# Three chunks instead of two projected per weight piece at the start of an adaLN + linear attention + top-2 MoE kernel, with later loads of x, another summing of wmod's second part and one scatter moved ahead of six casts

**Profiler page.** How to read it: one execution, slowest core, us unless ns; L and a number is a source line. 1 busy time by engine, 2 the same in 40 slices (tenths; PEclk the granted TensorE clock), 3 DMA queues, 4 the chain that set the end, 5 groups by cost and what they waited for, 6 DMA issues and landing times.

```text
span 1450.8 us, 23516 instructions; the slowest of 8 cores (1414.2 to 1450.8 us)
## 1 busy us (share of the span) xinstructions
PE 1258.2 (87%) x7554; PEld 615.6 (42%) x7554; DVE 670.7 (46%) x1744; ACT 436.3 (30%) x860; POOL 529.2 (36%) x566
## 2 busy tenths in 40 slices
PE   1677888499999999999972899999999998999996
PEld 1233433144444444444441444544443444444443
DVE  1334255366667766666656433323332333323331
ACT  1245332255555555455530111111111111111110
POOL 3000102022211112222202576666656665666651
PEclk9998898799999999999996899999998999999999
DMA  9996993748999998887698699528974886266222
GB/s 195 162 167 110 155 157 81 102 67 119 123 130 131 122 136 123 128 130 115 103 166 157 124 169 281 80 37 240 217 155 101 218 235 108 38 179 133 41 35 44
DMA packets 70518, 192.70 MB, mean 133 GB/s; under 512 B 41821, under 2 KB 42205, under 8 KB 59008
## 3 DMA queue, kind: packets, MB, share of 16 engines
q0 software_dynamic: 64640, 171.89, 68.9%
q1 hardware_dynamic: 5760, 19.31, 4.9%
HBM read 576.22 MB, written 76.09 MB: 450 GB/s over the span
## 4 chain that ended last, share of the span: by engine, by line
PE 72%; DMA 9%; DVE 9%; issue 6%; ACT 2%; POOL 1%; DVEq 1%; another core or an unknown queue 0%; ACTq 0%; POOLq 0%
PE R L1126 18%; PE R L624 16%; PE SB L1149 9%; PE SA L1149 9%; PE R L694 7%; PE T L588 4%; DMA mst<-wmod 4%; DMA xrows<-row,posi 3%; PE O L588 2%; DVE sg L1462 1%; DVE U L1452 1%; PE O L640 1%; DVE kd L1621 1%; DMA wo<-w2t 1%; DMA wv<-w2b,widx 1%
## 5 line engine op out<-in xcount | busy, mean ns | idle before, releaser
L1408 ACT ACTIVATE he<-R 128x512 bf16<-128x512 f32 x156 | 91.3, 597 | 549.1 <-PE R L1126 365.0
L467 POOL DMA_INDIRECT xrows<-row,posi x28 | 28.2, 1009 | 384.5 <-DVE posi L1603 341.2
L1126 PE MATMUL R<-wqk,hT 128*128 128x512 bf16 x672 | 161.7, 385 | 5.6 <-DVE hT L1477 3.3
L1126 PE MATMUL R<-wg,hT 128*128 128x512 bf16 x576 | 143.2, 390 | 6.1 <-issue 5.9
L1477 DVE TENSOR_SCALAR hT<-T,modc 128x128 bf16<-128x128 bf16 x424 | 111.5, 334 | 70.4 <-PE T L588 52.1
L1953 DVE SCALAR_TENSOR_TENSOR yb<-SA,gate,gbc 128x512 f32<-128x512 f32 x39 | 29.3, 750 | 232.8 <-PE SB L1149 147.4
L1149 PE MATMUL SA<-wv,heT 128*128 128x512 bf16 x336 | 127.6, 380 | 1.9 <-DVE heT L1946 1.5
L1149 PE MATMUL SB<-wv,heT 128*128 128x512 bf16 x336 | 127.4, 379 | 0.0
L624 PE MATMUL R<-wv,hT 128*128 128x512 bf16 x448 | 105.7, 384 | 21.9 <-DVE kd L1621 21.9
L694 PE MATMUL R<-wo,ogT 128*128 128x512 bf16 x496 | 117.1, 386 | 4.4 <-DVE ogT L1575 3.3
L1946 DVE COPY heT<-O 128x1024 bf16<-128x1024 bf16 x78 | 53.0, 689 | 136.6 <-remote 80.0
(11 more groups left out here) (313 smaller groups left out, 1954.6 us busy)
## 6 DMA issues: line engine op xcount, KB each, us to landing
w1b<-w1t POOLq DMA_DIRECT2D x48, 512.0 KB, 23.0
w2b<-w2m POOLq DMA_DIRECT2D x24, 512.0 KB, 15.4
xring<-x SPq DMA_DIRECT2D x18, 512.0 KB, 20.3
y<-xring SPq DMA_DIRECT2D x16, 512.0 KB, 7.6
mst<-wmod POOLq DMA_DIRECT2D x8, 768.0 KB, 13.4
mst<-wmod POOLq DMA_DIRECT2D x8, 512.0 KB, 26.0
wqk<-WqkT POOLq DMA_DIRECT2D x4, 1024.0 KB, 52.2
wv<-WvT POOLq DMA_DIRECT2D x4, 1024.0 KB, 76.2
```

Source lines behind the costliest of these rows:

```text
L1126: mm = pe.matmul(R[(4 * s + j) % 3], hT2[s % 2][:, k * 128:(k + 1) * 128], w1q[q][:, w0:w0 + 512], start=(k == 0), stop=(k == 7))
L1408: act.activation(out=he[s % 2][:, j * 512:(j + 1) * 512], in_=R[(4 * s + j) % 3], func=AF.Gelu).then_inc(a_he, 1)
```

**Starting point.**

| | us |
|---|---|
| device time, median of 3 runs | 1468.01 (1466.96 to 1473.92) |
| the profiled execution, span of its slowest core (first to last instruction) | 1450.8 |
| spans of the 8 cores in it | 1414.2 to 1450.8 |
| median less that span, taken as what lies around it | 17.2 |
| first value projection of chunk 0 on PE | at 76.65 |
| step i = 3 of the loop on PE | 233.90 to 304.43 |
| step i = 4 on PE | 304.43 to 343.90 |

**Task.**

```python
mod = silu(c) @ wmod                       # six vectors of 1024: sa, ca, ga, sb, cb, gb
ga, gb = sign * max(|.|, 0.25)
h = layernorm(x) * (1 + ca) + sa
q, k, v = h @ Wq.T, h @ Wk.T, h @ Wv.T     # 4 heads, 256 key and 512 value channels each
g = log_sigmoid(h @ Wgk1.T @ Wgk2.T + b) / 32          # decay per key channel
S_t = diag(exp(g_t)) S_{t-1} + k_t v_t^T ; o_t = q_t^T S_t
x = x + ga * ((rmsnorm(o) * silu(h @ Wg.T)) @ Wout.T)
h2 = layernorm(x) * (1 + cb) + sb
x = x + gb * moe(h2)                       # 8 experts, top 2, 1024 -> 2048 -> 1024, gelu
```

**Patch.**

- Chunk 2 joins chunks 0 and 1: `early_values` and `early_gate` do three projections per weight piece, and chunk 2's two query projections stand among the gates, its two key projections among the early heads. Its values go into the tile `sg`, its gates into `sgx`, which is slot 2 of `xring`; `x(2)` is therefore loaded a second time for the residual. Chunk 3 moves up in the same way, on its own tile `hTt`.
- SP loads `x(2)` after the sixth wmod piece has landed and `x(3)` after the last wqk piece; before, both were issued at once. The zero rows (1 MB to DRAM) move from the start to step 11 of the stores.
- wmod's second part: each piece writes its own 24 columns to a free bank, and DVE adds them to `modc` in SBUF (`mod_add`, eight times 128 x 24). There are four buffers instead of three. `wout_piece` goes in the order 0, 3, 1, 2, with other waits.
- The output projections of chunk 1 read its gated output from `kd[0]` and `qe` (`evict_og1`) and not from `ogT`.
- In step 3, POOL issues `scatter_rows(0)` ahead of the six casts.
- `h2T` of chunks 0 and 1 is written by ACT (`evict_h2` there, eight activations with a scale and a bias per partition) and not by DVE, from banks OB[0] and OB[1].
- ACT loads its silu table once for the 12 early gates, where it did so for 4 + 4 + 4.

The diff, cut to its core:

```diff
@@ SP
-                for c in range(1, 4):
-                    load_x(c, c)
-                sp.wait_ge(p_z, 1)
-                for t in range(2):
-                    sp.dma_start(out=y_d[N + t * 128:N + (t + 1) * 128, :], in_=gbc).then_inc(d_dump, 16)
+                load_x(1, 1)
+                sp.wait_ge(d_m1[5], 16)
+                load_x(2, 2)
+                sp.wait_ge(d_wqk[3], 16)
+                load_x(3, 3)
...
                 store_y(0)
+                sp.wait_ge(t_Tog, 6)
+                load_x(2, 2)
                 store_y(1)
@@ POOL
                 for k in range(8):
-                    if k >= 3:
-                        g.wait_ge(t_m2, k - 2)
+                    if k == 3:
+                        g.wait_ge(t_g, 11)
+                    elif k > 3:
+                        g.wait_ge(t_m2, 5 if k == 7 else k - 3)
...
-                g.wait_ge(t_g, 8)
+                g.wait_ge(t_g, 12)
                 wout_piece(0)
+                g.wait_ge(t_m2, 7)
+                wout_piece(3)
                 g.wait_ge(t_o, 8)
                 g.wait_ge(t_m2, 8)
-                for j in range(1, 4):
-                    wout_piece(j)
+                wout_piece(1)
+                wout_piece(2)
...
+                    if i == 3:
+                        scatter_rows(0)
...
                     precast(3 + (i - 3) * 6, 9 + (i - 3) * 6)
-                    if i == 3:
-                        scatter_rows(0)
                     scatter_rows(Rr)
@@ PE
-                def mod2_piece(k):
-                    if k == 0:
-                        pe.matmul(OB[1][:, 16:40], identb, zcols[:, 0:24], start=True, stop=False)
+                def mod2_piece(k, bank):
...
-                        mm = pe.matmul(OB[1][:, 16 + cc:17 + cc], mst2[k % 3][:, cc * 128:(cc + 1) * 128],
-                                       siluc[:, k:k + 1], start=False, stop=(k == 7 and cc == 23))
+                        mm = pe.matmul(bank[:, cc:cc + 1], mst2[b][:, cc * 128:(cc + 1) * 128],
+                                       siluc[:, k:k + 1], start=True, stop=True)
...
-                    project(R[n % 3], wv, h, hTs[c]).then_inc(t_v, 1)
+                    project(R[n % 3], wv, h, hTs[c] if c < 2 else hT).then_inc(t_v, 1)
...
-                for n in range(4):
-                    early_gate(n)
-                early_head(0)
-                early_head(1)
-                for n in range(4, 8):
-                    early_gate(n)
+                for h in range(NH):
+                    pe.wait_ge(d_wg[h], 16)
+                    early_gate(h, 0)
+                    if h == 3:
+                        pe.wait_ge(v_U, 8)
+                        mod2_piece(0, SB)
+                    early_gate(h, 1)
+                    early_gate(h, 2)
+                    if h == 0:
+                        pe.wait_ge(v_am, 2)
+                        project(OB[0], wqk, 0, hT).then_inc(t_q, 1)
...
                     if i == 3:
-                        pe.wait_ge(v_h2T, 1)
-                        pe.wait_ge(v_gbc, 2)
+                        pe.wait_ge(a_h2T, 1)
                         pe.wait_ge(d_rt, 16)
-                        route(OB[1][:, 0:8])
+                        route(OB[0][:, 0:8])
@@ ACT
+                def evict_h2(c):
+                    act.wait_ge(t_Th, c + 1)
+                    if c > 0:
+                        act.wait_ge(t_rt, c)
+                    for k in range(8):
+                        mm = act.activation(out=h2T[:, k * 128:(k + 1) * 128],
+                                            in_=Th2[c][:, k * 128:(k + 1) * 128], func=AF.Identity,
+                                            scale=modc[:, 32 + k:33 + k], bias=modc[:, 24 + k:25 + k])
+                    mm.then_inc(a_h2T, 1)
@@ DVE
+                def mod_add(k, bank):
+                    ve.wait_ge(t_m2, k + 1)
+                    if k == 0:
+                        ve.tensor_copy(out=modc[:, 16:40], in_=bank[:, 0:24]).then_inc(v_mod, 1)
+                    else:
+                        ve.wait_ge(v_mod, k)
+                        ve.tensor_tensor(out=modc[:, 16:40], in0=modc[:, 16:40], in1=bank[:, 0:24],
+                                         op=ALU.add).then_inc(v_mod, 1)
...
                     if i == 3:
                         normalize2(1)
-                        evict_h2(0)
-                    else:
-                        mask_scores(G)
+                        logits(0, OB[0])
+                        top2(0)
+                    mask_scores(G)
```

More of the change, by code:

```diff
@@ L701, in _ @@
                 pe.wait_ge(d_c, 64)
-                for c in range(3):
+                for c in range(2):
                     pe.wait_ge(v_xn, c + 1)
@@ L934, in _ @@
                 transposes(T, sgs, 8).then_inc(t_Tog, 1)
-                pe.wait_ge(a_v, 15)
+                pe.wait_ge(v_mod, 8)
+                project(R[0], wg, 2, hTt).then_inc(t_g, 1)
+                pe.wait_ge(v_ogT, 3)
+                transposes(T, sgs, 8, 8).then_inc(t_Tog, 1)
+                pe.wait_ge(a_g, 13)
+                project(R[2], wg, 3, hTt).then_inc(t_g, 1)
+                pe.wait_ge(v_xn, 5)
+                pe.wait_ge(v_ogT, 4)
+                transposes(T, xn, 8).then_inc(t_Tx, 1)
@@ L1724, in _ @@
-                copy_qeT(3)
-                ve.wait_ge(t_ga, 2)
-                ve.tensor_copy(out=gbc[:, 512:1024], in_=OB[1]).then_inc(v_gbc, 1)
-                copy_kdT(3)
-                stats1(4)
+                gated(2, 1)
+                decayed_q(7, R[0], qe, 7)
+                decayed_k(6, R[2], kd[1], 6)
+                state(2, 2)
+                decayed_k(7, R[1], kd[1], 7)
+                state(2, 3)
+                mod_add(7, R[0])
+                copy_qeT(3)
+                gated(2, 2)
@@ L1729, in _ @@
+                gated(2, 3)
+                copy_kdT(3)
+                ve.wait_ge(v_mod, 8)
+                ve.tensor_scalar_add(modc[:, 32:40], modc[:, 32:40], 1.0)
+                evict_og1(0)
+                clamp(modc[:, 16:24], modc[:, 16:24])
+                ve.wait_ge(a_gl, 8)
+                spread(16, 0).then_inc(v_dga, 1)
+                evict_og1(1)
                 ve.wait_ge(t_ebl, 4)
                 normalize(4)
-                ve.wait_ge(v_gbc, 2)
-                for hf in range(2):
-                    add_out(0, hf, R[hf])
-                    residual(0, hf)
@@ L1736, in _ @@
-                stats2(0)
-                evict_og(1, 0)
-                evict_og(1, 1)
-                mask_scores(3)
-                for hf in range(2):
-                    add_out(1, hf, R[hf])
-                    residual(1, hf)
-                evict_og(2, 0)
-                evict_og(2, 1)
-                normalize2(0)
-                stats2(1)
+                ve.wait_ge(t_ga, 1)
+                ve.tensor_copy(out=gbc[:, 0:512], in_=R[1]).then_inc(v_gbc, 1)
+                spread(16, 1).then_inc(v_dga, 1)
```

529 lines of the change are left out of this document (274 added, 255 removed).

**Predicted.** The prediction took PE to bound the kernel, through when step 4 starts: 73.6 + 151 work + 35 lost = 259.6, 44.8 us earlier. Span 1406 plus 17.2 around it gave 1423.2 us, range 1405 to 1442.

**Effect.** New time over old: 0.9714, so faster.

The changed kernel takes 0.9714 of the time of the kernel before (95% interval 0.9645 to 0.9783), which on 1468.0 us is 1426, a gain of 42 (32 to 52 by the interval); the forecast was 1423. The median of its six runs is 1434.72 us.

A forecast was written before the change was run, and what follows sets the result against it.

The forecast's parts named there:

- Start of the stretch: First value projection: at 73.6, from 76.65, as the weight stream loses the zero rows' 3.0 us.
- the bound of 6: First value projection: at the earliest 70.6, if the x loads count for the weight stream as well as the zero rows.
- Values and gates: Early projections: PE needs 6.4 to 7.1 us per piece, values take 27, gates 26; 3 us lost.
- Early heads: Four heads after the gates: ACT has 18.5 us in order, PE 12.5; 6 us lost.
- Scores, heads of chunk 2, ga, output: Between early heads and step 3: scores and chunk 2's heads lose 4 us, turns around ga 4.
- Step 3: Loop step 3: 4 us lost, 2 waiting for v_rk and 2 through evict_h2 on ACT.
- The scatter: Step 3: positions at 13 us, landing 7 us after issue, down at +22, normalize2(2) at +26; nothing left of the 21.71 stall.
- overhead and clock: Whole stretch up to step 4: loop-like overhead 9 us and slower clock 5.
- the front would fit better: Rival for the stretch before step 4: losses 20 and not 35, gain 60, time 1408; chance 0.13.
- only the scatter counts: Rival: other turns give back what the third chunk fills, gain 28, time 1440; chance 0.26 together with the late scatter.
- the scatter stays late: Rival for step 3: stall of 12 us, gain 33, time 1435; chance 0.26 together with only the scatter counting.
- the slower one: Rival for steps from 4 on: scatters land y later, y - 1.3 lost per step; 7.3 slower at y 6.1; chance 0.05.

The follow-up runs named there:

- e2: The changed kernel with chunk 0's scatter put back behind the six casts; 1427.40 to 1441.55 us.
- e4: The changed kernel with h2T of chunks 0 and 1 written by DVE again; 1415.96 to 1427.62 us.
- e3: The changed kernel with x(2), x(3) and the zero rows issued at the start again; 1415.22 and 1423.12 us.
- e7: The changed kernel with only the zero rows back at the start, x(2) and x(3) staying late; 1418.24 to 1423.13 us.
- e5: The changed kernel with the value copies ahead of softplus and scaled states on ACT; 1411.65 us for the one comparable execution.
- e12: The changed kernel with the value copies first on ACT and nothing else, more rounds; median 1413.67 us, ratio 0.9591 to the kernel before.
- e1: The kernel before with only chunk 0's scatter issued ahead of the six casts in step 3; 1442.77 and 1455.02 us.

**Why the prediction was right, and where its terms were not.**

**The start of step 4 was met, partly by errors that cancel.** Forecast 259.6, measured 259.5 in the mean (257.42 on core 1). But the forecast was worked out on core 3, and there it is 265.5: a gain of 38.9 for a forecast of 44.8. That all eight cores do this stretch alike did not hold either: the gain at step 4 is 33.2 us on core 0 and 46.3 on core 4, 40.7 in the mean. The hit on 259.6 is luck in part, and so is the nearness of the 42 in time (32 to 52) to 44.8.

**Start of the stretch.** Forecast 73.6, measured 72.7, so 3.7 in place of 3.0; run side by side, e2 and e4 against e3, it is 5.4. I priced the zero rows by the bytes of the weight stream, 1 MB as half of a 2 MB piece. Measured alone they are 4.5 (e7), and the x loads at most 1, so the total lies between my value and the bound of 6, and the reason that I gave for that bound (x counts as much as the zero rows) is not what the runs show. The Trainium skill ("DMA: Bandwidth & Descriptors", Issuing engines are not separate DMA queues) says that transfers of all issuing engines share the same 16 DMA engines; that shifting x frees at most 1 us agrees with it.

**Values and gates: the step that failed.** I had PE need 6.4 to 7.1 us per piece and twelve values in 27, losing 3 in all. They took 36.6 (the gates after them 28.4 up to the first early head, where I had 26). I counted PE and the stream and forgot ACT's order: three copies per piece stand behind a softplus that waits for PE. e5 and e12 show that changing it gives back 2.8 to 3.7 us, about half of it through the clock. The rest of the excess stands in the rows of core 1: a second wv piece that PE begins 7.1 to 8.0 us after the first and not 6.1, small waits for `gl`, `U` and `kd`, and a clock of 0.87 in the last quarter. No run takes these apart.

**Early heads.** Forecast 6 lost, measured 25.58 - 22.13 = 3.5 idle in the 25.6 us up to the scores of chunk 2. ACT was busy 20.15 of them, and yet the long wait of 3.93 in the earlier trace rows is gone and the longest at a head is 0.72: the projections between the heads cover ACT's work better than I allowed.

**Scores, heads of chunk 2, ga, output.** Forecast 8, measured 3.1 idle in 162.48 to 189.53 and none in the 18.17 behind. On core 1 PE waits for no wmod piece and no wo piece, as forecast; on six other cores it waits 0.5 to 3.1 us for a wo piece, which the prediction had at nothing.

**Step 3.** Forecast 4 lost, measured 8.0 idle of 49.72, at a clock of 0.93. The wait for `v_rk` is 2.94 for a forecast of 2; for `h2T` 2.15 for 1; that the logits of chunk 1 would stand behind a state step, 1.90, I had not seen. ACT's eight took 2.91 for my 3.2. The estimate by the Trainium skill, "ScalarE: Activation LUTs" (What ACT_TABLE_LOAD costs), 3.1, was a little nearer.

**The scatter.** The stall went to nothing on seven cores and to 2.5 us on core 5, as forecast; positions came 16 us into the step and not 13, and the scatter took 4.8 to 12.9 us to land, 8.4 in the mean of the six cores that show it, where I had 7. `normalize2(2)` came at +31.0 (core 1) and not at +26, which gave the scatter 5 us more than I had counted. Alone this edit is 19.4 us (e1), so forecast 21.7 for the stall was 2 high. POOL waited for x(2) until 213.12, but only 0.9 past the tile it also needed, and PE saw nothing of it.

**Sum of the losses.** Idle terms forecast 21 (3, 6, 4, 4, 4), measured 23.0; overhead and clock forecast 14, measured 161.92 - 151 = 10.9. Together 35 against 33.9. That is no hit of the single terms: values and gates (8.5 idle for 3) and step 3 were 9.5 too small, early heads and the part behind them 7.4 too large. The clock term was loose besides, as its own working gives 19.3 x 20 / 57.5 = 6.7 and not the 5 that the sum uses.

**The rivals.** That the front would fit better and gain 60 is out. That only the scatter counts (gain 28) is out: without the early scatter 25 of the 40.7 are still there (e2: 300.2 to 275.2). That the scatter stays late is out, and the slower one too: in steps 4 to 14 DVE waits for no scatter, on any core, and the longest wait of PE (core 1) is 1.2 us, so the casts had room. The step stays at 39.6. (At a y of 6.1 that rival would have lost 8.0 us, not 7.3.)

**What I called the part around the span.** I took 17.2 us to lie around it, the median less the span of another execution. In the changed kernel device time and span of one execution differ by 1.6 (1420.46 - 1418.9). The 17.2 were the difference between executions. It fell out of the forecast because the gain was subtracted from the median.

**What would show it.** Five signs held: values at 72.5 (70 to 76), step 4 at 257.4 (250 to 270), no wait of `normalize2` over 3 us, steps of 39.6, clock 0.95. One did not: waits for wv up to 1.37 on core 1 and 2.0 on core 3, not under 1.

**What to carry to other kernels.**

A transfer that someone waits for belongs ahead of bulk transfers issued on the same engine, and bulk that is moved must be followed to its own reader: 18 to 19 us were won by the first, and 6 to 7 lost in the rows by neglecting the second. Where one more unit of work is put on each weight piece, count the order of the engine that empties the banks as closely as PE's time, because a copy behind an activation that waits for PE is a turn that no busy share shows. Before a gain is booked to waits, split it into idle time and clock: of 2.8 us won at the values, 1.3 came with a higher granted clock, and 0.9 went again in the next stage with a lower one. Compare the start of a stage as a mean over cores, for the profiled core may be the latest by several us, and the same change gained 33 us on one core and 46 on another.

**What the runs showed of the hardware.**

- The landing of an indirect DMA of 128 rows depends on what was issued before it on the same engine: 32.23 us behind six casts, 4.8 to 12.9 with one wmod piece ahead and the casts behind it. Why the cores differ by that much was not tried; the casts right behind it are one candidate. A gather of 128 rows took 4.55 us to PE, and 14.1 with 2 MB issued just ahead (core 1).
- 1 MB of zero rows written at the start costs the weight stream 4.5 us, in which a piece of 2 MB read comes in 6.1: this write is dearer per byte than the weights. How much of that is the writing and how much the shape of the 4 transfers was not separated.
- Eight activations of 128x128 with scale and bias take 2.91 us on ACT (2.89 in a second place); eight such operations on DVE 2.10.
